# A Perceiver block on one core: context transposed group by group, every query projection between the two batches, one matrix group of bounds for each batch, GpSimd splitting the second batch during the attention

### What is the reference?

```python
x = x + xattn(layernorm(x), ctx, w_q, w_kv, w_concat)    # x (2, 512, 512), ctx (2, 8192, 512)
x = x + linear_attn(layernorm(x), w_qkv, ...)            # not touched
x = x + moe_ffn(layernorm(x), gate_w, Wu, Wv, Wo)        # not touched

def xattn(q, c, w_q, w_kv, w_concat):                    # 16 heads of 32, keys and values shared by all heads
    qh = (q @ w_q).reshape(B, 512, 16, 32).transpose(0, 2, 1, 3)
    k, v = split(c @ w_kv)                               # (B, 8192, 32) each
    p = softmax(einsum('bhid,bjd->bhij', qh, k) / sqrt(32))
    return einsum('bhij,bjd->bhid', p, v).transpose(0, 2, 1, 3).reshape(B, 512, 512) @ w_concat
```

### What does the change do?

- `transpose_context` takes one group of a pair with all four feature chunks, so it needs one landed group; the loader refills a ring slot as soon as that group is transposed. The loads of `x` and `w_q` go between the loads of context groups. TensorE runs 18 transpositions of the identity first.
- The queries of both batches are projected between the batches and kept in SBUF without the power-of-two scale. 
- The bounds of a batch are eight products into one bank (48 rows), read once by VectorE, once by ScalarE, once more by VectorE.
- The scaling and splitting of batch 1's queries, and the splitting of its keys, go to GpSimd, which starts when the last context product is done. The attention waits for them where batch 1 begins.
- ScalarE scales half of batch 1's keys and values; values go through four banks. The exponential's table is loaded between the batches.
- The `clear` product of banks 4 and 5 is gone: the first value product of a head carries `start`. The `clear` of banks 6 and 7 stays.

```diff
             for pair in range(2, PAIRS):
-                sp.wait_ge(s["ctx_tp"], DC * (pair - 1))
+                sp.wait_ge(s["ctx_tp"], 4 * (pair - 2) + 2)
                 load_group(2 * pair)
+                sp.wait_ge(s["ctx_tp"], 4 * (pair - 2) + 4)
                 load_group(2 * pair + 1)
+                (x in four parts at pairs 2 to 5, w_q in two at pairs 6 and 7)
...
         @block.gpsimd
+            pool.wait_ge(s["kv_mm"], PAIRS)
+            nc.gpsimd.tensor_scalar(q, q, qpow[:, 1:2], None, ALU.mult)        # 128x2048
+            nc.gpsimd.tensor_copy(high, q)                                     # 128x2048
+            nc.gpsimd.tensor_tensor(low, q, high, ALU.subtract)                # 128x2048
+            pool.wait_ge(s["kv_scaled"], 3)
+            pool.wait_ge(s["last_scaled"], 1)
+            nc.gpsimd.tensor_copy(key_high, keys)                              # 128x4096
+            nc.gpsimd.tensor_tensor(key_low, keys, key_high, ALU.subtract)     # 128x4096
...
         @block.scalar
-            for m in range(DC):
-                queries(1, m)
-            for m in range(DC):
-                bound_high(1, m)
-            nc.scalar.activation(key_high, kv[1].rearrange("p i n -> p (i n)"), ACT.Copy, scale=kinv[:, 1:2])
+            last_pairs = kv[1][:, PB // 2:].rearrange("p i n -> p (i n)")
+            nc.scalar.activation(last_pairs, last_pairs, ACT.Copy, scale=kinv[:, 1:2])
+            bound_high(1)
...
         @block.vector
-            for m in range(2):
-                queries_below(1, m)
...
-            nc.vector.scalar_tensor_tensor(key_low, kv[1].rearrange("p i n -> p (i n)"), kinv[:, 1:2], key_high, ...)
-            scale_kv(1, 0)
-            scale_kv(1, 1)
+            box_of_keys(1)
+            powers_of_keys(1)
+            scale_kv(1, 0)
+            values_low(0, PB - 1)
+            bound_gap(1)
...
+            bound_low(1)
...
         @block.tensor
-            def transpose_context(pair, f):
-                if f == 0:
-                    for g in (2 * pair, 2 * pair + 1):
-                        pe.wait_ge(ctx_loaded[g % 4], 16 * (g // 4 + 1))
...
+            def transpose_context(pair, blk):
+                g = 2 * pair + blk
+                pe.wait_ge(ctx_loaded[g % 4], 16 * (g // 4 + 1))
...
-            def bound(b, m):
...
-                nc.tensor.matmul(psum[:, bank, :], boxw[:, 0], qpos[b][:, m], start=True, stop=False)
-                nc.tensor.matmul(psum[:, bank, :], boxw[:, 1], qneg[b][:, m], start=False, stop=True)
+            def bounds(b):
...
+                for m in range(DC):
+                    for sign, part in enumerate((qpos, qneg)):
+                        last = nc.tensor.matmul(psum[0:BOX, BOUND_BANK[b], :], boxw[:, sign, m], part[b][:, m],
+                                                start=(m == 0 and sign == 0), stop=(m == DC - 1 and sign == 1))
...
             for m in range(DC):
                 project_queries(0, m)
+            transpose_context(PB, 0)
+            transpose_context(PB, 1)
+            for m in range(DC):
+                project_queries(1, m)
             for pair in range(PB, PAIRS - 1):
+                i = pair - PB
                 transpose_context(pair + 1, 0)
-                transpose_context(pair + 1, 1)
+                if i == BOUND_AT:                       # 2
+                    bounds(0)
                 multiply_context(pair)
-                    if i <= DC:
-                        pe.wait_ge(s["box_read"], i)
-                        pe.wait_ge(s["box_ready"], i)
                 transpose_values(0, i)
-                transpose_context(pair + 1, 2)
-                transpose_context(pair + 1, 3)
-                if i < DC:
-                    pe.wait_ge(s["v_copied"], i + 1)
-                    bound(0, i)
+                transpose_context(pair + 1, 1)
             multiply_context(PAIRS - 1)
-            for m in range(DC):
-                if m == DC - 1:
-                    bound(1, 0)
-                project_queries(1, m)
...
+            bounds(1)
...
             def values(g):
                 if step == 0:
                     pe.wait_ge(s["out_slot_free"], n + 1)
-                    clear(4 + n % 2, LT * OC)
...
-                            mm = nc.tensor.matmul(psum[:, 4 + n % 2, t * OC:(t + 1) * OC], lhs, v, start=False, ...)
+                            mm = nc.tensor.matmul(psum[:, 4 + n % 2, t * OC:(t + 1) * OC], lhs, v,
+                                                  start=step == 0 and a == 0 and t == 0 and part == 0, ...)
```

More of the change, by code:

```diff
@@ L256, in perceiver_block @@
         ctx_dram = ctx_in.rearrange("b m d -> (b m) d").rearrange("(g t p) d -> g p t d", p=P, t=4)
-        turns = [("ctx", 0, f) for f in range(DC)]
+        turns = []
         for pair in range(PAIRS):
[L262 to L270, removed]
+            if pair == PB:
+                turns += [("x", b, half) for b in range(B) for half in range(2)] + [("q", 0, 0), ("q", 0, 1)]
+            turns += [("ctx", pair, n) for n in range(4)]
+            if pair == PB:
+                turns += [("q", 1, 0), ("q", 1, 1)]
         turn_of = {turn: n for n, turn in enumerate(turns)}
@@ L303, in _ @@
                 load_group(g)
-            for b in range(B):
-                load(resid[:, b * LT:(b + 1) * LT], x_dram[:, b * LT:(b + 1) * LT], s[f"x_loaded{b}"])
-            load(wq_sb, w_q.rearrange("(c p) n -> p c n", p=P), wq_loaded)
             for pair in range(2, PAIRS):
-                sp.wait_ge(s["ctx_tp"], DC * (pair - 1))
+                sp.wait_ge(s["ctx_tp"], 4 * (pair - 2) + 2)
                 load_group(2 * pair)
+                sp.wait_ge(s["ctx_tp"], 4 * (pair - 2) + 4)
                 load_group(2 * pair + 1)
+                if pair < 6:
+                    b, half = divmod(pair - 2, 2)
+                    tiles = slice(b * LT + half * (LT // 2), b * LT + (half + 1) * (LT // 2))
+                    load(resid[:, tiles], x_dram[:, tiles], s[f"x_loaded{b}"])
+                elif pair < 8:
+                    cs = slice((pair - 6) * (DC // 2), (pair - 5) * (DC // 2))
+                    load(wq_sb[:, cs], w_q.rearrange("(c p) n -> p c n", p=P)[:, cs], s[f"wq_loaded{pair - 6}"])
             qv = qparts.rearrange("p (c j) l -> p c j l", j=4)
@@ L324, in load_bounds @@
             def load_bounds(b):
[L326 to L329, removed]
+                sp.wait_ge(s["box_ready"], b + 1)
+                heads_of = slice(b * H, (b + 1) * H)
+                load(qparts[3 * DH:3 * DH + 1, heads_of], box_hi[b][0:H], s[f"box_loaded{b}"])
+                load(qparts[3 * DH + 1:3 * DH + 2, heads_of], box_lo[b][0:H], s[f"box_loaded{b}"])
             load_queries(0)
@@ L431, in _ @@
                     .then_inc(s["unit_rows"], 1)
+            pool.wait_ge(s["unit_rows"], 8)
+            pool.wait_ge(s["powers_ready"], B)
+            pool.wait_ge(s["q_pos"], B * DC)
+            pool.wait_ge(s["q_neg"], B * DC)
+            pool.wait_ge(s["kv_mm"], PAIRS)
+            q = queries[1].rearrange("p c n -> p (c n)")
+            high, low = (part.rearrange("p c n -> p (c n)") for part in (qhi[1], qlo[1]))
+            nc.gpsimd.tensor_scalar(q, q, qpow[:, 1:2], None, ALU.mult).then_inc(s["late_q_scaled"], 1)
+            pool.wait_ge(s["late_q_scaled"], 1)
+            nc.gpsimd.tensor_copy(high, q).then_inc(s["late_q_hi"], 1)
+            pool.wait_ge(s["late_q_hi"], 1)
+            nc.gpsimd.tensor_tensor(low, q, high, ALU.subtract).then_inc(s["late_q_ready"], 1)
+            pool.wait_ge(s["late_q_ready"], 1)
+            pool.wait_ge(s["kv_scaled"], 3)
+            pool.wait_ge(s["last_scaled"], 1)
+            keys = kv[1].rearrange("p i n -> p (i n)")
+            nc.gpsimd.tensor_copy(key_high, keys).then_inc(s["late_key_hi"], 1)
+            pool.wait_ge(s["late_key_hi"], 1)
+            nc.gpsimd.tensor_tensor(key_low, keys, key_high, ALU.subtract).then_inc(s["late_key_lo"], 1)
         @block.scalar
@@ L514, in _ @@
                 copy_kv(pair)
[L515 to L518, removed]
+                copy_turned(pair + 1, 1)
+                if pair == 5:
                     layernorm_std(0)
+                if pair >= 5:
+                    weights_high(2 * (pair - 5))
+                    weights_high(2 * (pair - 5) + 1)
             tokens_high(0, 0)
@@ L522, in _ @@
             copy_kv(PB - 1)
-            copy_turned(PB, 0)
-            for m in range(DC):
-                queries(0, m)
             tokens_high(1, 0)
             tokens_high(1, 1)
[L528 to L539, removed]
-            for m in range(DC):
-                queries(1, m)
-            for m in range(DC):
-                bound_high(1, m)
-            nc.scalar.activation(key_high, kv[1].rearrange("p i n -> p (i n)"), ACT.Copy, scale=kinv[:, 1:2])\
-                .then_inc(s["key_hi"], 2)
             act.wait_ge(consts_ready, CONSTS)
```

(148 more changed lines are left out.)

282 lines of the change are left out of this document (135 added, 147 removed).

### What did one profiled run look like?

How to read it: one execution, slowest core, us unless ns; L and a number is a source line. 1 busy time by engine, 2 the same in 40 slices (tenths; PEclk the granted TensorE clock), 3 DMA queues, 4 the chain that set the end, 5 groups by cost and what they waited for, 6 DMA issues and landing times.

```text
span 1608.4 us, 43453 instructions
## 1 busy us (share of the span) xinstructions
PE 1509.9 (94%) x19282; PEld 998.1 (62%) x19282; DVE 1357.7 (84%) x1164; ACT 1145.3 (71%) x1347; POOL 12.1 (1%) x37
## 2 busy tenths in 40 slices
PE   6887849999999999999999999999999979997998
PEld 4565525666666666666666666666666668876876
DVE  2675658999999999999999999999999977676666
ACT  2344448999999999999999999999999924043111
POOL 0020000000000000000000000000000000000000
PEclk9998969999999999999999999999999999999999
DMA  8744440000000000000000000000000030130001
GB/s 295 260 153 149 117 114 2 2 2 2 2 2 2 2 2 2 3 2 2 2 2 2 2 2 2 2 3 2 2 2 2 31 142 0 48 110 1 1 1 53
DMA packets 38855, 61.42 MB, mean 38 GB/s; under 512 B 3282, under 2 KB 14610, under 8 KB 38418
## 3 DMA queue, kind: packets, MB, share of 16 engines
q1 hardware_dynamic: 38676, 58.71, 11.2%
HBM read 51.27 MB, written 2.10 MB: 33 GB/s over the span
## 4 chain that ended last, share of the span: by engine, by line
PE 89%; DVE 6%; ACT 2%; issue 2%; DMA 2%; PEldq 0%; SPq 0%; DVEq 0%; ACTq 0%
PE psum L1386 29%; PE psum L1433 27%; PE psum L1189 12%; PE psum L1405 8%; PE psum L1218 4%; PE psum L1230 3%; DMA arena<-in_ctx_dram 1%; PE psum L1570 1%; PE psum L1572 1%; PE psum L1571 1%; PE psum L1179 1%; DVE late_parts L719 1%; PE psum L1257 1%; ACT arena L558 1%; DVE resid L1116 0%
## 5 line engine op out<-in xcount | busy, mean ns | idle before, releaser
L973 DVE TENSOR_TENSOR arena<-arena 128x2048 bf16<-128x2048 f32 (+1 forms) x512 | 1004.5, 2020 | 52.2 <-ACT arena L558 49.5
L558 ACT ACTIVATE arena<-psum 128x1024 f32<-128x1024 f32 x1024 | 967.6, 1028 | 77.7 <-PE psum L1386 77.0
L1433 PEld LDWEIGHTS psum<-arena 128*128 128x128 bf16 x14336 | 548.7, 98 | 221.4 <-DVE arena L973 36.1
L1386 PE MATMUL psum<-arena 98*128 98x512 f16 x2048 | 614.5, 381 | 10.8 <-PEq L1372 8.4
L1433 PE MATMUL psum<-arena 128*128 128x65 f16 x14336 | 585.4, 194 | 1.4 <-DVE arena L973 1.4
L1386 PEld LDWEIGHTS psum<-arena 98*128 98x128 f16 x2048 | 130.9, 98 | 124.8 <-ACT arena L558 109.5
L1189 PE MATMUL psum<-late_parts 128*128 128x512 f32 x864 | 204.3, 393 | 2.5 <-DVE late_parts L719 1.8
L1189 PEld LDWEIGHTS psum<-late_parts 128*128 128x128 f32 x864 | 162.0, 189 | 37.5 <-DVE late_parts L719 2.5
L1405 PE MATMUL psum<-arena,resid 128*33 128x512 f32 x496 | 131.4, 608 | 0.0
L1218 PE MATMUL psum<-ident,arena 128*128 128x128 f32 x512 | 71.2, 302 | 20.4 <-DMA arena<-in_ctx_dram 9.6
L1218 PEld LDWEIGHTS psum<-ident,arena 128*128 128x128 f32 x512 | 65.5, 157 | 29.2 <-issue 26.3
(11 more groups left out here) (181 smaller groups left out, 687.7 us busy)
## 6 DMA issues: line engine op xcount, KB each, us to landing
arena<-in_ctx_dram SPq DMA_DIRECT2D x32, 1024.0 KB, 7.7
resid<-in_x_dram SPq DMA_DIRECT2D x4, 1024.0 KB, 10.5
arena<-in_L_attn_w_qkv_dram SPq DMA_DIRECT2D x3, 1024.0 KB, 7.6
arena<-arena SPq DMA_DIRECT2D x8, 256.0 KB, 4.2
arena<-in_L_ffn_Wu_dram SPq DMA_DIRECT2D x8, 256.0 KB, 5.4
arena<-in_L_ffn_Wv_dram SPq DMA_DIRECT2D x8, 256.0 KB, 5.3
arena<-in_L_ffn_Wo_dram SPq DMA_DIRECT2D x2, 1024.0 KB, 8.7
out_dram<-resid SPq DMA_DIRECT2D x8, 256.0 KB, 2.2
```

The lines of the kernel that those rows point to most:

```text
L558: nc.scalar.activation(prob[:, g % NP], psum[:, sl:sl + 2, :].rearrange("p a n -> p (a n)"), ACT.Exp, scale=SCALE).then_inc(s["exp_done"], 1)
L973: nc.vector.tensor_tensor(prob_lo[:, first:first + size].rearrange("p a n -> p (a n)"), both, hi, ALU.subtract)\
L1386: last = nc.tensor.matmul(psum[:, 2 * (g % 2) + a, :], kparts[0:3 * DH + 2, first:first + P], qparts[0:3 * DH + 2, b * H + h, :], start=Tr ...
L1433: mm = nc.tensor.matmul(psum[:, 4 + n % 2, t * OC:(t + 1) * OC], lhs, v, start=False, stop=False, skip_group_check=True)
```

### How fast was the old version?

| | us |
|---|---|
| median of 3 runs | 1613.36 |
| lowest and highest run | 1610.60, 1618.02 |
| the profiled execution's own time | 1610.14 |
| its span | 1608.4 |
| TensorE busy | 1509.9 (94%) |
| VectorE busy | 1357.7 (84%) |
| ScalarE busy | 1145.3 (71%) |
| GpSimd busy | 12.1 (1%) |
| first context product, start | 32.19 |
| first score product, start | 236.80 |

### What did the forecast say?

Ahead of the first score the kernel was taken as bound by hand-overs as much as by TensorE. From 1613.4 us, 17 for the bound pairs, 22 before the first score and 3 in the attention gave 1571 us, range 1555 to 1590.

### Faster or slower?

Faster: a run takes 3.5% less time than it did.

The changed kernel took 1557.22 us (median of four runs, 1555.91 to 1558.29) against 1612.07 us in four runs of the kernel before (1613.36 was the median of the first three): a ratio of 0.9653, with a 95% interval of 0.9626 to 0.9679, some 55 us less. The profiled execution took 1558.29 us with a span of 1556.5 us.

What follows compares the result with a forecast made beforehand.

Steps and rivals of the forecast that it cites:

- The four pairs with a bound: Context pairs from 107.66 to 161.21 us: 13.4 us each would fall to 8.3, saving about 17 us.
- The stretch from the last context product to the first score: Ahead of the attention: 44.7 us would fall to 22 to 23, 22 us saved.
- its price between the batches: Moved projection: costs 11.3 us between the batches; faster loading in batch 0 gives about as much back, so nothing counted.
- 3 us net: Attention: at most 8 us from 28 clears leaving, less GpSimd passes slowing nearly full VectorE; net gain 3 us.
- The strongest way to the other side: Attention's start: GpSimd passes hold up VectorE's low parts some 50 us, ending about 1622 us; slower by over 0.5%: 0.03.

### Why was the prediction right, and where its terms were not?

The main cause of the 55 us: two waits ahead of the attention went away. Four bounds, each made, read and released in turn, had stretched the first four context pairs of batch 1, and context transposed by pairs of groups behind the loads of `x` and `w_q` had stretched batch 0. Put into the kernel before without the rest, these two gave 1570.4 us, a ratio of 0.9724 (0.9704 to 0.9743), 44 us; the first score came at 192.88 us, against 236.80 before and 190.96 with the whole change. Of the 43.9 us by which it came earlier 3.7 are not the two waits but a branch of TensorE ahead of the first score, 4.09 us long before and 0.37 us here, whose cause is open. The clears of the attention give another 7.8 us: put back, the kernel took 1565.0 us instead of 1557.2. In the changed kernel little is left for all else that the change does, but this little is a difference of two larger things: where GpSimd's passes were held back, or ScalarE and VectorE made the split, the first score came at 182.72 and 181.94 us, so that the rest of the change won 10 to 11 us ahead of it and GpSimd took 8 to 9 of them back.

The forecast was 1571 us, 1555 to 1590, and 1557.2 came: faster as forecast, within the range, near its lower end. Term by term:

- The four pairs with a bound were to shrink from 53.55 us to 36, by 17. They took 33.2 us, 20.4 less; with the bounds alone changed, 35.5. The mechanism was right. Missing was that a pair would also fall from 8.3 to 7.7 us, where with the bounds alone changed it took 8.4 to 8.8, and that the pairs behind the four, which the estimate left as they were, would take 4.6 us less.
- The stretch from the last context product to the first score was to fall from 44.7 to 22 or 23 us. It fell to 26.0. The estimate left out that GpSimd's passes would hold up VectorE there: two instructions of 0.68 us took 8.44, and with GpSimd held back until they were done the stretch was 6.7 us shorter.
- That the projection leaves this stretch was counted as part of the 22 us, and its price between the batches (11.3 us) as paid by faster loading. The sum came out right: 14.8 us won in batch 0 and 12.6 us lost between the batches. But this was two independent things. With single groups and the bounds, and the projection left where it was, batch 0's gain was kept, the first score came at 192.88 us, and the projection took 11.1 us behind the last product. On TensorE moving it saved nothing. What left the stretch behind the last product besides it, above all the split of batch 1's keys (3.71 us of ScalarE and then 4.50 of VectorE, in the chain as long as it stood there), was mostly lost again to GpSimd. No run moves the projection alone, so its own worth is not shown. Between the batches it took 13.15 us, where the one projection there took 10.9 before, and the windows of the changed kernel show why (window, its length, busy time and instructions of TensorE, its weight loads, VectorE, ScalarE and GpSimd, granted clock, DMA share, GB/s):

```profile
72.00:83.00 11.00, 10.94 (x50) 8.91 (x48) 10.57 (x43) 5.23 (x9) 7.34 (x8) 1.00 0.01 1
83.00:90.00 7.00, 4.61 (x33) 4.04 (x33) 6.70 (x15) 6.45 (x10) 0.00 (x0) 0.87 0.43 150
90.00:105.00 15.00, 15.00 (x64) 12.16 (x64) 1.85 (x5) 2.67 (x5) 0.00 (x0) 0.84 0.21 70
```

  From 83 to 90 us TensorE was busy for 4.6 of 7 us, held up by ScalarE's copies of batch 0's queries, which stood behind a 5.15 us wait for the power-of-two scale (`qpow`). In the window behind that gap, in which the projection ran, the granted clock averaged 0.84, where it was 1.00 from 72 to 83 us under the projection of batch 0.
- In the attention 3 us net were counted: at most 8 from the clears, less what GpSimd takes from VectorE. The clears gave 7.8 in full, since most of GpSimd's passes fall ahead of the attention, and only the last one, 8.26 us long, reaches into it. The attention took 9.1 us less in the traces: sized too low by about 6 us.
- The strongest way to the other side, GpSimd holding up VectorE's low parts at the start of the attention, was a real mechanism and sized too high. Forced into the attention but for the beginning of the first, the five passes made it 14.4 us longer, not 50, and the kernel took 1565.1 us.

On that mechanism the Trainium skill, page "SBUF — State Buffer", section "SBUF: two separate sides", says that VectorE, in an instruction with two SBUF inputs, and a GpSimd instruction that reads SBUF lock a pair of ports against each other for a whole instruction, the loser blocking fully. The trace agrees: VectorE's instructions did not run at a lower rate beside a pass but ended about their own length after it: 0.5 us for the two of 0.68 us, and 2.1 us for three of 2.29 us where the passes fell into the attention. The same skill's page "Perfetto Trace Analysis", section "Optimizing Scalar/DVE Operations", warns that moving work between these two may not help because of that. Here the split done by ScalarE and VectorE instead took 1554.0 us against 1557.2 with GpSimd, within each other's intervals.

What stays open: why the rest of the block took 3.1 us longer in the trace of the changed kernel (329.2 us against 326.1). The traces of all six experiments have 329.0 to 330.7 us there, also where the bounds or the groups alone were changed, so it belongs to no one part of the change. Open too is what made TensorE's branch ahead of the attention take 4.1 us before and 0.45 us after, and which of three things (single groups, the order of the loads, the transpositions at the start) won how much of batch 0.

### What carries over to other kernels?

When a small result is read by two other engines before its bank may be used again, put several of them into one bank and read them once; here that made four pairs of 13.4 us into pairs of 8.9. Before work is moved out of a stretch that ends last, ask whether the place it goes to also lies on the chain: the projection held TensorE 13.15 us between the batches and 11.1 behind them, so that only what had stood in turn behind it could be won. And before an idle GpSimd is given work, look at what VectorE must do at the same moment, since here an instruction of 0.7 us waited for a pass of 4, and one of 1.2 us for most of a pass of 10.

### What did the runs show of the hardware?

- VectorE, in instructions with two SBUF inputs, and GpSimd excluded each other instruction by instruction. With the passes held back into the attention, one low part of 1,024 columns, 1.22 us when alone, started at 202.47 us and took 8.97 us, against a GpSimd pass of 9.88 us from 200.48: it ended 1.1 us after that pass.
- GpSimd lost too: its passes over the keys took 3.94 and 8.26 us in the changed kernel, and 5.54 and 9.88 us while VectorE ran the attention.
- TensorE's compare-and-branch took 0.37 to 0.45 us in six kernels and 4.09 and 5.40 us in two; two of the six have the same code from the branch on as those two. Inside both long branches the DMA queues carried two instruction transfers, of 0.02 and 0.01 MB (at 233 us in the kernel before, at 214 to 215 with the bounds alone changed), and inside the six short ones none. The Trainium skill, page "Runtime: NRT & Kernel Launch", section "Instruction fetch mechanics", tells of stalls where a branch's target has to be fetched. The transfers fit that; that the branch waited for them is not shown.
